# Self attention's opening: 19 places for K and V, seven arrival semaphores, another order of the first tile's work

### What is the reference?

```python
# x: (4, 1024, 512), k and v: (1, 2048, 512), all float32
def attn(q, k, v):                       # q = layernorm(x)
    scale = q[:, ::256].reshape(b, -1)   # rows 0, 256, 512, 768 of the batch: one factor per key
    qk = einsum('bsd,btd->bst', q, k)
    return einsum('bst,btv->bsv', softmax(qk * scale[:, None, :]), v)
x = x + attn(layernorm(x), k, v)
x = x + cross_attention(layernorm(x), ctx)   # not touched
x = x + ffn(layernorm(x))                    # not touched
```

### What was edited?

The raw tiles get 19 places: the seven, and the twelve rows of `scale` that belong to batches 1 to 3. Only the last 13 transfers share a place with a K tile and wait until it is turned. Each transfer also waits for the arrival of the one seven earlier, since seven semaphores count arrivals. Scales 1 to 3 are loaded behind the whole split of V, and are normalized one tile later. The first scales are loaded behind the eighth K tile instead of the fourth, and VectorE's work on them stands among the K tiles. GpSimd takes V's low parts 0 to 7 and VectorE 8 to 15, behind the first row maximum. On TensorE the K tiles are turned between score blocks. ScalarE writes the second rows' high part behind V tile 8 instead of 13, and takes the first exponential behind V tile 13, once the four first low parts are done.

```diff
--- before.py
+++ after.py
@@ -116,7 +116,13 @@
         neg_max, total, inv_total = sb("neg_max", [P, 1]), sb("total", [P, 1]), sb("inv_total", [P, 1])
         spare = sb("spare", [P, D])
         raw = [prob[:, j, :] for j in range(NB)] + [out[:, :], x_add[:, :], spare[:, :]]
-        RAWS = len(raw)
+        raw += [scale[:, b, j, :] for b in range(1, B) for j in range(NB)]
+        PLACES = len(raw)
+        raw += raw[PLACES - T1C:T1C]
+        assert len(raw) == 2 * T1C
+        ARRIVALS = 7
+        POOL_V = T1C // 2
+        IN_PROB = 4
         scale_stats, scale_mean_var = sb("scale_stats", [P, NB, 6]), sb("scale_mean_var", [P, NB, 2])
         scale_var, scale_rstd, scale_power = sb("scale_var", [P, NB]), sb("scale_rstd", [P, NB]), sb("scale_power", [P, NB])
         scores = ps("scores", [P, NB, BANK])
@@ -126,7 +132,7 @@
         o_ps = ps("o_ps", [P, D])
         k_ps = [pT_ps[0][:, :, :], pT_ps[1][:, :, :], o_ps[:, :].rearrange("p (c n) -> p c n", n=P)]
 
-        raw_in = [sem(f"raw_in{i}") for i in range(RAWS)]
+        raw_in = [sem(f"raw_in{i}") for i in range(ARRIVALS)]
         k_turned, k_high, k_low = sem("k_turned"), sem("k_high"), sem("k_low")
         v_high, v_low, v_low_pool = sem("v_high"), sem("v_low"), sem("v_low_pool")
         scale_in = [sem(f"scale_in{b}") for b in range(B)]
@@ -154,11 +160,11 @@
         summed = sem("summed")
 
         def wait_raw(eng, m):
-            eng.wait_ge(raw_in[m % RAWS], 16 * (m // RAWS + 1))
+            eng.wait_ge(raw_in[m % ARRIVALS], 16 * (m // ARRIVALS + 1))
 
         def wait_v_split(eng):
-            eng.wait_ge(v_low, T1C // 2)
-            eng.wait_ge(v_low_pool, T1C // 2)
+            eng.wait_ge(v_low_pool, POOL_V)
+            eng.wait_ge(v_low, T1C - POOL_V)
 
         GROUPS_W = len(weights) * DC
         LAST_GROUPS = GROUPS_W + FULL
@@ -190,13 +196,12 @@
                     sp.dma_start(one(x1_t, t), out[:, :]).then_inc(stored, 16)
 
                 def load_raw(m):
-                    gone = m - RAWS
-                    if 0 <= gone < T1C:
-                        sp.wait_ge(k_turned, gone + 1)
-                    elif gone >= T1C:
-                        sp.wait_ge(v_low_pool if gone % 2 else v_low, (gone - T1C) // 2 + 1)
+                    if m >= ARRIVALS:
+                        sp.wait_ge(raw_in[m % ARRIVALS], 16 * (m // ARRIVALS))
+                    if m >= PLACES:
+                        sp.wait_ge(k_turned, m - T1C + 1)
                     source = one(k_t, m) if m < T1C else one(v_t, m - T1C)
-                    sp.dma_start(raw[m % RAWS], source).then_inc(raw_in[m % RAWS], 16)
+                    sp.dma_start(raw[m], source).then_inc(raw_in[m % ARRIVALS], 16)
 
                 def load_scale(b):
                     sp.dma_start(scale[:, b, :, :], rows_of_scale[b].partition_broadcast(P)).then_inc(scale_in[b], 16)
@@ -205,15 +210,15 @@
                 load_norm(0)
                 for m in range(2 * T1C):
                     load_raw(m)
-                    if m == KB - 1:
+                    if m == 2 * KB - 1:
                         load_scale(0)
                     if m == 2 * KB:
                         load_norm(1)
                 load_norm(2)
+                wait_v_split(sp)
+                load_add(0)
                 for b in range(1, B):
                     load_scale(b)
-                wait_v_split(sp)
-                load_add(0)
                 store(0)
                 with sp.Fori(0, tiles - 3) as t:
                     load_norm(t + 3)
@@ -253,16 +258,18 @@
 
                 step(0)
                 scale_step(0)
-                step(1)
-                for i in range(1, T1C, 2):
+                for i in range(POOL_V):
+                    if i == 1:
+                        step(1)
                     pool.wait_ge(v_high, i + 1)
-                    pool.tensor_tensor(vs[1][:, i, :], raw[(T1C + i) % RAWS], words(vs[0][:, i, :]),
+                    pool.tensor_tensor(vs[1][:, i, :], raw[T1C + i], words(vs[0][:, i, :]),
                                        ALU.subtract).then_inc(v_low_pool, 1)
+                step(2)
                 for b in range(1, B):
-                    step(b + 1)
+                    step(b + 2)
                     scale_step(b)
-                with pool.Fori(0, tiles - B - 1) as t:
-                    step(t + B + 1)
+                with pool.Fori(0, tiles - B - 2) as t:
+                    step(t + B + 2)
 
             @block.tensor
             def _(pe):
@@ -278,7 +285,7 @@
                     if i >= len(k_ps):
                         pe.wait_ge(k_low, i - len(k_ps) + 1)
                     for dc in range(DC):
-                        last = pe.transpose(k_ps[i % len(k_ps)][:, dc, :], raw[i % RAWS][:, dc * P:(dc + 1) * P], ident[:, :])
+                        last = pe.transpose(k_ps[i % len(k_ps)][:, dc, :], raw[i][:, dc * P:(dc + 1) * P], ident[:, :])
                     last.then_inc(k_turned, 1)
 
                 def score(t, j):
@@ -345,15 +352,14 @@
                 pe.sem_inc(turned, 2)
                 pe.sem_inc(p_turned, NB + 1)
                 pe.sem_inc(weighed, 2)
-                for i in range(3 * KB):
+                for i in range(KB):
                     turn_k(i)
-                    if i == KB - 1:
-                        turn(0)
+                turn(0)
                 for j in range(NB):
+                    for i in range((j + 1) * KB, min(j + 2, NB) * KB):
+                        turn_k(i)
                     pe.wait_ge(k_low, KB * (j + 1))
                     score(0, j)
-                    for i in range(3 * KB, 4 * KB) if j == 0 else ():
-                        turn_k(i)
                 turn(1)
                 tile(0, 2)
                 with pe.Fori(0, tiles - 3) as t:
@@ -403,7 +409,7 @@
 
                 def high_v(i):
                     wait_raw(act, T1C + i)
-                    act.activation(vs[0][:, i, :], raw[(T1C + i) % RAWS], ACT.Copy).then_inc(v_high, 1)
+                    act.activation(vs[0][:, i, :], raw[T1C + i], ACT.Copy).then_inc(v_high, 1)
 
                 act.sem_inc(exped, 2)
                 for i in range(T1C):
@@ -412,10 +418,11 @@
                         high_n(0)
                 for i in range(T1C):
                     high_v(i)
+                    if i == POOL_V:
+                        high_n(1)
                     if i == T1C - 3:
-                        high_n(1)
-                wait_v_split(act)
-                exp(0)
+                        act.wait_ge(v_low_pool, IN_PROB)
+                        exp(0)
                 with act.Fori(0, tiles - 2) as t:
                     tile(t, 2)
                 tile(tiles - 2, 1)
@@ -478,7 +485,7 @@
 
                 def low_v(i):
                     dve.wait_ge(v_high, i + 1)
-                    dve.tensor_tensor(vs[1][:, i, :], raw[(T1C + i) % RAWS], words(vs[0][:, i, :]),
+                    dve.tensor_tensor(vs[1][:, i, :], raw[T1C + i], words(vs[0][:, i, :]),
                                       ALU.subtract).then_inc(v_low, 1)
 
                 def scale_group(b, j):
@@ -507,10 +514,10 @@
                                       ALU.subtract).then_inc(last_low, 1)
 
                 def next_scales(t, j):
+                    if isinstance(t, int) and 1 < t <= B:
+                        scale_normal(t - 1, j)
                     if isinstance(t, int) and 0 < t < B:
-                        scale_normal(t, j)
-                    if isinstance(t, int) and t + 1 < B:
-                        scale_group(t + 1, j)
+                        scale_group(t, j)
 
                 def tile(t, ahead):
                     invert(t)
@@ -547,31 +554,29 @@
                 for i in range(KB):
                     low_k(i)
                 low_n(0)
+                for i in range(KB, 2 * KB):
+                    low_k(i)
                 for j in range(NB):
                     scale_group(0, j)
-                for i in range(KB, 3 * KB):
+                for i in range(2 * KB, 3 * KB):
                     low_k(i)
                 for j in range(NB):
                     scale_normal(0, j)
+                for i in range(3 * KB, T1C):
+                    low_k(i)
                 scale_block(0, 0)
-                for i in range(3 * KB, 4 * KB):
-                    low_k(i)
+                scale_block(0, 1)
                 normalize(1)
-                scale_block(0, 1)
-                for i in (0, 2, 4):
-                    low_v(i)
                 scale_block(0, 2)
-                for i in (6, 8, 10):
-                    low_v(i)
                 scale_block(0, 3)
                 low_n(1)
                 row_max(0)
-                for i in (12, 14):
+                for i in range(POOL_V, T1C):
                     low_v(i)
-                for t in range(B):
+                for t in range(B + 1):
                     tile(t, 2)
-                with dve.Fori(0, tiles - 2 - B) as t:
```

(3 more changed lines are left out.)

### Where does the old version spend its time?

The page is one execution under the profiler, slowest core; times in us unless marked ns, Lnnn a source line. Parts: engine busy times, 40 slices in busy tenths (PEclk is TensorE's granted clock), DMA queues, the critical chain, the costliest instruction groups (busy, mean ns, idle before and its releaser), DMA issues. The chain is left out here.

```text
span 3947.6 us, 63765 instructions
## 1 busy us (share of the span) xinstructions
PE 3813.9 (97%) x19160; PEld 2546.1 (64%) x19161; DVE 2409.6 (61%) x6222; ACT 1442.7 (37%) x1793; POOL 1486.7 (38%) x842
## 2 busy tenths in 40 slices
PE   8999999999998999999999999999999999988997
PEld 6888888888877444444444444444444777766885
DVE  6444444444457688878888888888887533424245
ACT  3111121132233454545555455544554312113332
POOL 1000000000013766776666766667764122220033
PEclk9999999999999999999999999999999999998999
DMA  4001000145554322222211222222202343328587
GB/s 155 32 32 32 32 32 32 60 168 180 189 180 166 85 56 57 53 56 56 45 35 37 56 56 57 56 57 53 56 20 83 123 146 111 106 95 275 165 306 277
DMA packets 224707, 381.84 MB, mean 97 GB/s; under 512 B 17544, under 2 KB 102056, under 8 KB 224428
## 3 DMA queue, kind: packets, MB, share of 16 engines
q1 hardware_dynamic: 197196, 309.73, 27.1%
q0 software_dynamic: 13120, 43.00, 2.9%
q10 hardware_dynamic: 14112, 25.70, 1.7%
HBM read 229.71 MB, written 148.66 MB: 96 GB/s over the span
## 5 line engine op out<-in xcount | busy, mean ns | idle before, releaser
L1096 DVE CUSTOM_DVE_ANT_0 xf_unread<-xa_mx_ps,mask_q 128x402 bf16<-128x402 f32 x1984 | 1034.0, 573 | 293.9 <-PE xa_mx_ps L1089 157.0
L1712 ACT ACTIVATE probs<-xa_scores 128x1024 f32<-128x1024 f32 (+1 forms) x416 | 417.6, 1024 | 417.4 <-PE xa_scores L1586 412.1
L1712 ACT ACTIVATE xa_probs<-xa_scores 128x1024 f32<-128x1024 f32 (+1 forms) x416 | 417.3, 1024 | 399.8 <-PE xa_scores L1586 399.8
L1586 PE MATMUL xa_scores<-mask_t,ident_b 128*128 128x512 bf16 (+1 forms) x1664 | 549.6, 388 | 0.0
L1547 POOL TENSOR_TENSOR xa_sums<-xa_sums,probs 128x1024 f32<-128x1024 f32 x220 | 519.7, 2383 | 18.1 <-POOL xa_sums L1547 14.5
L1547 POOL TENSOR_TENSOR xa_sums<-xa_sums,xa_probs 128x1024 f32<-128x1024 f32 x220 | 519.6, 2382 | 18.2 <-POOL xa_sums L1547 15.6
L1089 PE MATMUL xa_mx_ps<-xa_kp,queries 96*128 96x402 f32 x1024 | 364.2, 417 | 1.5
L1089 PE MATMUL xa_mx_ps<-xf_kp,queries 96*128 96x402 f32 x960 | 340.9, 417 | 0.0
L1580 PE MATMUL xa_scores<-queries,xf_kp 97*128 97x512 f32 (+1 forms) x832 | 284.4, 423 | 15.8 <-ACTq L1734 8.2
L1089 PEld LDWEIGHTS xa_mx_ps<-xa_kp,queries 96*128 96x128 f32 x1024 | 181.7, 189 | 174.1 <-DVE xf_maxima L1096 113.5
L1580 PE MATMUL xa_scores<-queries,xa_kp 97*128 97x512 f32 (+1 forms) x832 | 285.3, 424 | 1.8 <-ACT probs L1712 1.8
(11 more groups left out here) (394 smaller groups left out, 7396.7 us busy)
## 6 DMA issues: line engine op xcount, KB each, us to landing
ex_src<-sorted_in SPq DMA_DIRECT2D x78, 256.0 KB, 2.7
sorted_out<-ex_made ACTq DMA_DIRECT2D x78, 256.0 KB, 2.5
queries<-qT_high SPq DMA_DIRECT2D x30, 512.0 KB
xf_kp<-kT_high SPq DMA_DIRECT2D x16, 800.5 KB, 12.2
xa_kp<-kT_high SPq DMA_DIRECT2D x16, 800.5 KB
rows<-in_ctx SPq DMA_DIRECT2D x16, 768.0 KB, 4.9
values<-cxl_v SPq DMA_DIRECT2D x48, 256.0 KB
kT_high<-cxl_kT_high SPq DMA_DIRECT2D x12, 768.0 KB, 4.0
```

Source lines behind the costliest of these rows:

```text
L1096: return dve.tensor_tensor_reduce(out=unread[slot % 2][:, :], in0=scores[:, 0:MKEYS], in1=mask_q[:, half * QB + qt, MFIRST[kb]:MFIRST[kb] ...
L1586: last = pe.matmul(scores[pr][0:keys, jj, :], ident_b[0:keys, 0:keys], mask_t[0:keys, kt, queries], start=False, stop=True)
L1712: act.activation(prob[ring][pr][0:keys, :, :], scores[pr][0:keys, :, :], ACT.Exp, scale=SCALE).then_inc(exped, 1)
```

### What were the times without the change?

| | |
|---|---|
| time, median of 3 | 3945.95 us (3943.71 to 3953.03) |
| profiled execution, its own time | 3949.41 us |
| its span | 3947.6 us |
| mean granted TensorE clock | 0.986 |
| PE busy | 3813.9 us (97%) |
| DVE busy | 2409.6 us (61%) |
| ACT busy | 1442.7 us (37%) |
| POOL busy | 1486.7 us (38%) |

### Did it help?

New time over old: 0.9971, so close to no change.

The changed kernel took 3933.01 us (median of 20 runs, 3926.67 to 3938.94), the kernel before 3944.6 us (20 runs, 3937.77 to 3953.03). The ratio is 0.9971, 95% interval 0.9965 to 0.9977. Of 3944.6 us that is 9.1 to 13.8 us less, 11.4 at the middle.

The account below looks back on a forecast made before the run. TensorE was taken to set self attention's 32 tiles once tile 1's first blocks begin. Earlier start 10.7 plus clock 2.4 minus waiting 1.3 gave 11.8 us, taken as 11: 3935.0 us predicted, range 3930.5 to 3941.0.

Parts of the forecast that it names:

- within 0.3%: Whole kernel: time stays within 0.3% of before, chance 0.54, against 0.43 for faster and 0.03 for slower by over 0.3%.
- TensorE's late start of tile 1: Self attention's opening: tile 1's score blocks start only at 42.46 us, after 7.76 us idle; an earlier start brings the gain.
- the late low part: Second rows, before: late because ScalarE copies fourteen V tiles ahead of the high part, with 4.75 us on a V transfer.
- 10.7 us: Tile 1's score blocks on TensorE: start at 31.8 us instead of 42.46, 10.7 us earlier.
- The score blocks of tile 0: TensorE, opening after the change: tile 0's score blocks expected to end near 30 us.
- The 34.7 us: TensorE before the change: the time given as the end of tile 0's score blocks.
- 1.8: Second rows, after the turn and the high part at 0.58: low part expected to follow in about 1.8 us.
- The step that a short wait would keep the clock: TensorE at tile 1's start: a short gap avoids granted clock 0.50, saving 2.4 us more.
- 1.3 us of waiting for the first low part of the probabilities: Tile 0's body: VectorE arrives at about 41 us, so TensorE waits some 1.3 us, given back.
- The forecast's net of both: Self attention's opening: 2.4 us gained by keeping the clock, less 1.3 us of waiting for the probabilities' first low part.
- The sum for self attention: Whole change: 10.7 + 2.4 - 1.3 = 11.8 us gained, taken as 11; nothing later in the program moves.
- The strongest other way: Opening: slow-clock K pipeline, V's low parts end near 50 us, idle moves before tile 0's weighing; stays 3946 us; no separate chance.

### Why was the prediction right in its time, and where its steps missed?

**The main cause.** The change is faster because VectorE no longer splits V ahead of tile 0's last multiplications and the second rows' low part, on which tile 1's score blocks wait. Those blocks start at 33.34 us instead of 42.46, and self attention's last addition, taken as its end, stands 9.19 us earlier (810.27 against 819.46). With only six of VectorE's low parts of V put back ahead, in the changed kernel, the blocks started at 42.89, self attention ended at 819.44 and the kernel took 3944.75 us, ratio 0.9994 (0.9984 to 1.0004) to the kernel before. It is the start that counts: from tile 0's row maximum, which VectorE takes right behind that low part, to the end of self attention it took 777.14 us before and 777.06 after, and 776.7 to 778.7 in all eight traces.

**Why it could not be moved alone.** In the kernel before the V transfers and VectorE's queue are one chain. V tile 7 takes the place of V tile 0, and VectorE began on that tile's low part only at 31.00 us. The second rows' low part comes at the end, behind ScalarE's high part:

```profile
31.00 1.18 DVE L481 TENSOR_TENSOR sa_v_low<-rows,sa_v_high 128x512 fp32r<-128x512 f32 x1
...
41.71 0.69 DVE L441 TENSOR_TENSOR sa_nT_low<-sa_nT_ps,sa_nT_high 128x512 fp32r<-128x512 f32 x1 [1.10 <-ACT sa_nT_high L368]
```

With seven places and ScalarE's high part behind V tile 13, a low part of V tile 0 that stands behind the second rows' low part would wait for itself. So by the code VectorE's move needs either more places or an earlier high part; the change has both.

**Time and range.** 3935.0 us was forecast, 3930.5 to 3941.0, with 0.43 for faster by over 0.3%; measured were 3933.01 and a ratio of 0.9971, just short of 0.3%, and "within 0.3%" had 0.54. That TensorE's late start of tile 1 was the whole prize was right.

**What held the start.** The prediction put the late low part down to ScalarE: fourteen V copies ahead of the high part and a 4.75 us wait for a V transfer. Both are in the trace before, where the high part ran last, at 41.10 us, and VectorE waited 1.10 us for it. This step missed the queue behind it. With the 19 places alone, ScalarE wrote the high part at 33.87 us and the blocks still started at 41.01: six low parts of V on VectorE took 8.9 us first. The places alone brought 1.02 us, the new order alone, with seven places, 5.97, both together 9.19. V's low parts moved behind the maximum, on top of the places, brought 4.96. Each of these is from one trace, and two traces of one kernel differed by 0.91.

**How much earlier.** 10.7 us were forecast, 9.12 came. The score blocks of tile 0 ended near 31.0 us and not 30: TensorE waited 1.16 us for a K low part while VectorE took the scales' statistics, and 0.70 us at 24.76 ahead of a K turn. The 34.7 us that the prediction gave as the end of these blocks before was the end of the turn behind them; they ended at 34.3. From the blocks' end to the start it took 2.4 us instead of 1.8. Of these the turn waited 0.29 us for the normalizing of the second rows, which took 1.45 us beside GpSimd's low parts, against 0.55 without them; turn, high part and low part took the other 2.07 (31.27 to 33.34).

**The clock.** The step that a short wait would keep the clock, for 2.4 us more, failed in the profiled run: the clock was at 0.50 behind a wait of 1.41 us, until 37.2 us. In another run of the same kernel it stayed at 1.00 there and fell at 48 us instead, and with the places and only V's low parts moved it stayed at 1.00 behind a wait of 1.41 us too. What decides it stays open. The Trainium skill, TensorE: Matmul & The Clock Gate, Part 1, calls the ramp to full clock run-variable, and the two runs of the changed kernel agree: the last turn of four matmuls that took 1.06 us began at 11.70 us in one and at 8.93 in the other, and those from the next but one on took 0.60 to 0.66.

**What was given back.** 1.3 us of waiting for the first low part of the probabilities were forecast; 0.35 came at half clock, 1.82 in the runs with full clock. These two steps are one: VectorE's stretch from the maximum to that low part, 33.2 to 47.9 us, sets when the weighing begins. With twelve turns of the identity put into the first wait the clock was full, the second wait grew to 1.82, and self attention ended at 810.04. The forecast's net of both, 2.4 - 1.3 = 1.1 us, was 0.07 (9.19 - 9.12): tile 1's blocks took 10.05 us instead of 10.72, since the slow stretch was 3.3 us instead of 4.9, and the weighing began 0.96 us instead of 0.35 behind the start of the turn ahead of it.

**The rest of the measured difference.** The sum for self attention was 11.8 us forecast, 9.19 measured, yet the medians differ by 11.6. The interval, 9.1 to 13.8 us, holds 9.19. From the last addition to the span's end it took 3128.1 us before, 3122.0 after, 3128.4 in a second run of the changed kernel, and from 3116.8 to 3140.4 in kernels with the opening changed otherwise: the later stages wander by more than the 2.4 us in question. Whether any of these belong to the change stays open; that the total lay so near the forecast is partly luck.

**The strongest other way**, K turned at the slow clock so that V's low parts end near 50 us and nothing is gained, did not come: they ended at 43.0 us.

### What carries over to other kernels?

When a wait is put down to the last small operation of a chain, look at what that operation's engine did just before: a transfer wait on one engine and a queue of optional work on another can both be in front, and removing the first alone brings little (1.02 of 9.19 us here). Put work that nobody needs yet behind the operation that releases the bottleneck engine, and count such work at its price beside its neighbour engine. For a change of 0.3%, compare the end of the stage that was changed, since the whole program's time wandered by more than the gain (3926.67 to 3938.94 us in 20 runs of the changed kernel). That end wanders too, by 0.91 us between two traces here, so a step of 1 us needs more than one trace.

### What did the runs show of the hardware that was not expected?

- VectorE's subtraction of two 128x512 operands in SBUF took about 0.6 us alone (four in 2.48 us), and 1.75 us and 4.48 / 3 = 1.5 us while GpSimd did the same kind of work. The normalizing took 1.45 us instead of 0.55. A multiplication with one operand in PSUM kept its 0.68, and the maximum its 2.27. The Trainium skill, GPSIMD Engine Reference, section 1, Specifications, says that the SBUF interfaces are shared with VectorE, with contention for a two-port mode or two SBUF inputs; the subtractions, each with two SBUF inputs, agree. In which mode the normalizing ran, no trace here shows.
- TensorE's granted clock differed between two runs of one kernel, at the same wait of 1.41 us: 0.50 at 34 to 36 us in one, 1.00 in the other. A third kernel, with the same wait, kept 1.00. A fall there cost nothing, since VectorE was later anyway; one behind the second wait came with a last addition 0.91 us later.
